# The first batch multiplies by W before the attention: two matrix products swapped, four buffers, and a longer unrolled head in a two-layer graph network

## The chip, the cores and the metric

The kernel runs on one core of a Trainium2 chip. The metric is the device time of one execution in microseconds (us). The engines of the core are named as in the profile: PE (TensorE, the matmuls), DVE (VectorE), ACT (ScalarE), POOL (GpSimd) and SP (SyncE, which here issues every DMA, transposes included). Each engine works through its own list of instructions in order; semaphores order them against each other.

## What is computed

x is 16 batches of 1024 rows by 512, adj a sparse 1024 by 1024 matrix of zeros and ones that all batches share.

```python
# layer 0
h = maximum(layernorm(x), 0)
hW = h @ W                                  # 1024 x 512
s1, s2 = hW @ a[:512], hW @ a[512:]
e = leaky_relu(s1[:, :, None] + s2[:, None, :], 0.2) * adj
att = softmax(e, axis=2)                    # 1024 x 1024
x = x + elu(att @ hW + beta * hW)
# layer 1
h = maximum(layernorm(x), 0)
x = x + (adj @ h) @ weight + bias
```

## The kernel before

A batch is cut into T = 8 row tiles of 128 rows (P = 128); a width of 512 is K = 4 blocks; half a batch is 4 tiles. Each fp32 operand of a product is split into two fp16 parts, `_hi` and `_lo`, and each product is three matmuls (hi by hi, hi by lo, lo by hi).

Per batch, layer 0 makes for each row tile n: the statistics of the layer norm (STATS0, DVE), the scale and shift (RSTD0 on POOL, SHIFT0 on DVE, for four tiles at a time), h0 (RELU0, ACT), its parts (H0_HI on ACT, H0_LO on POOL), and two dot products with the columns of W·a (DOTS, DVE), whose results PE spreads over the partitions of a PSUM bank (SPREAD, L824). Then for each row of the attention: SCORES (ACT), LEAKY and MASK (DVE), EXP (ACT), DIAGONAL (DVE, which adds beta on the diagonal), ROWS_HI (ACT), ROWS_LO (DVE), and TURN, two DMA transposes into `PT_hi` and `PT_lo`. The attention matrix is not normalised; the denominators come in at the end, as `z_rows`.

Since att @ (h @ W) = (att @ h) @ W, PE works in two steps. ATT makes (att @ h) transposed, in two halves of four column blocks with 24 matmuls each; it needs every tile of h0 and four turned row tiles. GT_HI (ACT) and GT_LO (DVE) move each block out of PSUM as `gT`. GW multiplies by W, 12 matmuls for a row tile. So a batch takes 96·2 + 48·2 = 288 matmuls. ELU_EXP, ELU and ADD_X follow, then layer 1: STATS1, RSTD1, SHIFT1, RELU1, H1_HI, H1_LO, then Y (128 matmuls, adj by h1, against the transposed `adjT`) and OUT (96 matmuls with the second weight). All four kinds of group use the same four PSUM banks `sums0..3`.

The order on every engine is written out by tables of slot numbers, one `Times` object for each kind of work. The first list is for the steady state; those behind it are for the first batches, counted from the start. An engine emits in order of slot. The tables for the start (LOAD_W, COLUMNS, SUM_W, W_HI, SUM_ADJ, ADJ_HI, TURN_ADJ and so on) set when the weights and adj are loaded, scaled, split and turned. In the kernel before, batches 0 and 1 have start lists, two iterations are written out, and a loop of 7 rounds with two batches each follows.

What stands in the code and is named below: W_in and w2_in (the fp32 weights) lie in the buffer of x1, so x of batch 0 is loaded twice: LOAD_X into `x_in` for the layer norm, and RELOAD_X into `x1` once the weights are split. h0, probs and rows have two buffers each. The largest entry of each weight comes from `pool.partition_all_reduce` (PEAKS, L496), and whether adj has a low part from a second one (PEAK_LOW, L502). Before the first ATT, PE spreads the eight column results of W·a.

## Time and profile before

| | us |
|---|---|
| median of 3 runs | 1906.02 (1903.26 to 1907.28) |
| the profiled execution, its own time | 1906.71 |
| its span in the profile | 1904.8 |
| PE busy | 1797.9 (94%) |
| DVE busy | 1454.4 (76%) |
| ACT busy | 1052.4 (55%) |
| POOL busy | 791.5 (42%) |

PE is busy in nearly all of the span, so what matters is where it isn't: in the first 98 us, in two short places up to 160 us, and at the end. A row of the timeline reads: start, duration, engine, line, operation, output <- input, count, and in brackets the idle time ahead and what ended it.

### The profile page before, as it was taken

What the parts mean: (1) busy time and instruction counts of PE and PEld (TensorE: products, weight loads), DVE (VectorE), ACT (ScalarE), POOL (GpSimd) and SP (SyncE); (2) the same over time, 40 slices, a digit from 0 to 9 for tenths busy, and PEclk for the clock granted to TensorE, in tenths of its full rate; (3) what the DMA queues carried; (4) which work ended last, traced back from release to release, by engine and by line L of the source; (5) the groups of instructions that cost most, each with busy time, mean ns of one, the idle gap of its engine ahead of it and who ended that gap; (6) DMA issues with size and microseconds to landing.
All of it is one profiled execution on the core that took longest, in us unless ns stands there. A gap on an engine that the chain in (4) does not pass through costs nothing.

```text
span 1904.8 us, 26506 instructions
## 1 busy us (share of the span) xinstructions
PE 1797.9 (94%) x8328; PEld 821.1 (43%) x8328; DVE 1454.4 (76%) x2454; ACT 1052.4 (55%) x1600; POOL 791.5 (42%) x650
## 2 busy tenths in 40 slices
PE   1099999999999999999999999999999999999989
PEld 0043444444444444444444444444444444444434
DVE  6886878877787878788787778878787887877332
ACT  6676465464656546465654646555565555655231
POOL 2214435353543535354352544435254443526042
PEclk9999999999999999999999999999999999999999
DMA  8675562563546355354635545463554646354311
GB/s 233 163 163 133 121 169 77 150 152 108 155 119 160 88 145 159 103 158 111 167 88 144 143 119 160 107 159 100 144 145 116 161 95 163 107 144 109 80 45 45
DMA packets 363924, 248.00 MB, mean 130 GB/s; under 512 B 295824, under 2 KB 295824, under 8 KB 363792
## 3 DMA queue, kind: packets, MB, share of 16 engines
q1 hardware_dynamic: 363792, 246.22, 49.7%
q8 instruction: 85, 1.39, 0.3%
q14 instruction: 47, 0.39, 0.1%
HBM read 141.30 MB, written 33.55 MB: 92 GB/s over the span
## 4 chain that ended last, share of the span: by engine, by line
PE 87%; issue 4%; DVE 2%; POOL 2%; ACT 1%; DMA 0%; DVEq 0%; ACTq 0%; SPq 0%; POOLq 0%
PE sums L858 64%; PE sums L864 11%; PE sums L870 11%; POOL x L508 1%; PE s_rows L824 1%; DVE stats_of L806 0%; DMA x_in<-in_x_dram 0%; POOL rstd L491 0%; DVE probs L777 0%; POOL h_lo L527 0%; DVE probs L783 0%; POOL h_lo L515 0%; POOL x L521 0%; DVE gT_lo L732 0%; DVE elu L737 0%
## 5 line engine op out<-in xcount | busy, mean ns | idle before, releaser
L858 PE MATMUL sums<-PT,h_hi 128*128 128x512 f16 x2048 | 611.0, 380 | 8.1 <-issue 8.0
L858 PE MATMUL sums<-PT,h_lo 128*128 128x512 f16 x1024 | 389.0, 380 | 0.0
L508 POOL TENSOR_TENSOR x<-x,elu 128x512 f32<-128x512 f32 x128 | 171.2, 1343 | 397.4 <-DVE elu L739 207.0
L527 POOL TENSOR_TENSOR h_lo<-h,h_hi 128x512 f16<-128x512 f32 x128 | 166.0, 1298 | 390.2 <-ACT h_hi L627 381.1
L858 PEld LDWEIGHTS sums<-PT,h_hi 128*128 128x128 f16 x2048 | 200.5, 98 | 251.3 <-issue 11.3
L864 PE MATMUL sums<-adjT_hi,h_hi 128*128 128x512 f16 x1024 | 243.4, 380 | 8.7 <-POOL h_lo L515 7.4
L870 PE MATMUL sums<-adjT_hi,h_lo 128*128 128x512 f16 x1024 | 243.1, 380 | 0.0
L515 POOL TENSOR_TENSOR h_lo<-h,h_hi 128x512 f16<-128x512 f32 x128 | 170.7, 1337 | 125.6 <-ACT h_hi L617 125.6
L858 PE MATMUL sums<-w_hi,gT_hi 128*128 128x512 f16 x512 | 195.2, 381 | 5.9 <-DVE gT_lo L732 5.9
L755 DVE SCALAR_TENSOR_TENSOR rows_lo<-probs,scale,rows_hi 128x1024 f16<-128x1024 f32 x128 | 168.0, 1312 | 40.5 <-ACT rows_hi L595 34.2
L858 PE MATMUL sums<-w_lo,gT_hi 128*128 128x512 f16 x512 | 195.1, 381 | 0.0
L858 PE MATMUL sums<-w_hi,gT_lo 128*128 128x512 f16 x512 | 195.1, 381 | 0.0
L858 PE MATMUL sums<-w_hi,yT_hi 128*128 128x512 f16 x512 | 194.0, 379 | 0.0
L858 PE MATMUL sums<-w_lo,yT_hi 128*128 128x512 f16 x512 | 194.0, 379 | 0.0
L858 PE MATMUL sums<-w_hi,yT_lo 128*128 128x512 f16 x512 | 194.0, 379 | 0.0
L621 ACT ACTIVATE h<-x,shift,rstd 128x512 f32<-128x512 f32 x128 | 103.3, 808 | 159.8 <-DVE shift L684 132.6
L632 ACT ACTIVATE h<-x_in,shift,rstd 128x512 f32<-128x512 f32 x128 | 101.8, 807 | 140.2 <-DVE s L802 72.1
L582 ACT ACTIVATE elu<-sums,z_rows 128x512 f32<-128x512 f32 x128 | 87.8, 686 | 164.2 <-PE sums L858 162.7
L777 DVE SCALAR_TENSOR_TENSOR probs<-s_rows,s,probs 128x1024 f32<-128x1024 f32 x128 | 163.8, 1280 | 13.9 <-ACT probs L611 12.2
L521 POOL TENSOR_TENSOR x<-x,bias_rows 128x512 f32<-128x512 f32 x128 | 172.1, 1358 | 0.0
L595 ACT ACTIVATE rows_hi<-probs,scale 128x1024 f16<-128x1024 f32 x128 | 145.9, 1140 | 35.0 <-DVE probs L763 35.0
L783 DVE CUSTOM_DVE_ANT_0 probs<-probs,adj_in 128x1024 f32<-128x1024 f32 x128 | 156.4, 1222 | 4.6
(93 smaller groups left out, 2549.0 us busy)
## 6 DMA issues: line engine op xcount, KB each, us to landing
adj_in<-in_adj_dram SPq DMA_DIRECT2D x128, 512.0 KB, 3.9
x_in<-in_x_dram SPq DMA_DIRECT2D x128, 256.0 KB, 3.8
x<-in_x_dram SPq DMA_DIRECT2D x128, 256.0 KB, 2.9
out_dram<-x SPq DMA_DIRECT2D x128, 256.0 KB, 2.3
h_hi<-in_adj_dram SPq DMA_DIRECT2D x4, 512.0 KB, 6.5
h_lo<-in_adj_dram SPq DMA_DIRECT2D x4, 512.0 KB, 7.6
PT<-rows_hi SPq DMA_TRANSPOSE x128, 3.4
PT<-rows_lo SPq DMA_TRANSPOSE x128, 3.2
```

The source lines that it names most:

```text
L508: pool.tensor_tensor(x1[:, n, :], x1[:, n, :], elu[:, n % 2, :], ALU.add).then_inc(x1_ready, 1)
L515: pool.tensor_tensor(h1_lo[:, n, :], h1[:, n % 2, :], h1_hi[:, n, :], ALU.subtract)\
L521: pool.tensor_tensor(x1[:, n, :], x1[:, n, :], bias_rows[:, :], ALU.add).then_inc(x1_bias_ready, 1)
L527: pool.tensor_tensor(h0_lo[:, b.parity, n, :], h0[:, n % 2, :], h0_hi[:, b.parity, n, :], ALU.subtract)\
L595: act.activation(rows_hi[:, n % 2, :], probs[:, n % 2, :], ACT.Copy, scale=p_scale)\
L621: act.activation(h1[:, n % 2, :], x1[:, n, :], ACT.Relu, bias=shift1[:, n:n + 1], scale=rstd1[:, n:n + 1]).then_inc(h1_ready, 1)
L755: dve.scalar_tensor_tensor(rows_lo[:, n % 2, :], probs[:, n % 2, :], p_scale, rows_hi[:, n % 2, :], ALU.mult, ALU.subtract).then_inc(rows_ ...
L777: dve.scalar_tensor_tensor(own, s2_rows[b.parity][:, :], s1[:, b.parity, n:n + 1], own, ALU.add, ALU.max)\
L783: dve.tensor_tensor_reduce(own, own, adj_in[:, n % 2, :], 1.0, -HUGE, ALU.mult, ALU.max, top[:, n:n + 1])\
L858: last = pe.matmul(bank, stationary, moving, start=(j == 0), stop=(j == len(pairs) - 1))
L864: pe.matmul(sums[d][:, :], h1_hi[:, j, cols], adjT_hi[:, j, rows], start=(start and j == tiles[0]), stop=False)
L870: last = pe.matmul(sums[d][:, :], h1_lo[:, j, cols], adjT_hi[:, j, rows], start=False, stop=(stop and j == tiles[-1]))
```

## The change

Batch 0 alone takes the products in the other order. `weights_first` is true for it: its ATT is now h·W, one row tile at a time, with 12 matmuls (96 in all), out of h0 turned by DMA (TURN_H0, two transposes of 128x512 a tile, put into halves of PT that the attention doesn't use yet). GT_HI and GT_LO write the result, scaled, over `h0_hi` and `h0_lo` of batch 0. Its GW is att·(hW), one row tile of the output at a time, with 24 matmuls (192 in all), and needs only its own turned row tile and all of hW. The count of matmuls is the same, 288.

With it come: x of batch 0 is loaded once, into x1, and its RELOAD_X falls away; the weights lie in `h0_hi`/`h0_lo` of batch 1, and ACT's pass for the peaks writes into gT_lo; batch 0 has four buffers for h0 (two of them h1's) and for probs (two of them gT's); both uses of partition_all_reduce are replaced by a PE spread and a DVE reduction; the scales of the two weights are made apart; four iterations are written out (HEAD = 4) with start lists for batches 0 to 3, and the loop has 6 rounds; `rows_turned` has a semaphore for each tile; and the first half of batch 0's Y starts with the first four tiles of h1, as only the last batch's did.

```diff
+HEAD = 4
+WEIGHTS_FIRST = 1
@@ the PE: groups
                 for n in tiles_at(ATT.of(b), time):
                     half, c = divmod(n, K)
                     cols, rows = slice(c * P, (c + 1) * P), slice(half * HALF, (half + 1) * HALF)
                     bank_free("att", b, half, c)
+                    if b.weights_first:
+                        pe.wait_ge(w_split, 1)
+                        pe.wait_ge(h0_turned[n], b.count(32, 32))
+                        turned_hi, turned_lo = (h0T_of(b, part, n) for part in range(2))
+                        products(sums[c][:, :], [
+                            pair for k in range(K) for pair in (
+                                (turned_hi[:, k, :], w_hi[:, k, :]),
+                                (turned_hi[:, k, :], w_lo[:, k, :]),
+                                (turned_lo[:, k, :], w_hi[:, k, :]))
+                        ]).then_inc(att_done, 1)
+                        continue
...
+                    if b.weights_first:
+                        mine = slice(n * P, (n + 1) * P)
+                        pe.wait_ge(gT_lo_ready, b.count(T, T))
+                        pe.wait_ge(rows_turned[n], b.count(32, 32))
+                        products(sums[n % 4][:, :], [
+                            pair for j in range(T) for pair in (
+                                (PT_hi[:, j, mine], h0_hi[:, b.parity, j, :]),
+                                (PT_hi[:, j, mine], h0_lo[:, b.parity, j, :]),
+                                (PT_lo[:, j, mine], h0_hi[:, b.parity, j, :]))
+                        ]).then_inc(gw_done, 1)
+                        continue
...
-                    early = b.last and half == 0
+                    early = (b.first or b.last) and half == 0
@@ SP
+                for n in tiles_at(TURN_H0[b.number] if b.weights_first else [], time + SLOTS * (b.number if b.weights_first else 0)):
...
+                    for part, rows in ((0, h0_hi), (1, h0_lo)):
+                        sp.dma_start_transpose(h0T_of(b, part, n), rows[:, b.parity, n, :]).then_inc(h0_turned[n], 16)
                 for n in tiles_at(LOAD_X.of(b), time):
-                    at_least(sp, h0_ready, b.count(T, n + 1 - 4))
-                    sp.dma_start(x_in[:, n % 4, :], tile_of(x, b, n)).then_inc(x_loaded[n % 4], 16)
+                    if b.first:
+                        sp.dma_start(x1[:, n, :], tile_of(x, b, n)).then_inc(x_reloaded[n], 16)
@@ ACT and DVE
+                    if b.weights_first:
+                        act.activation(h0_hi[:, b.parity, n, :], sums[c][:, :], ACT.Copy, scale=HW_SCALE).then_inc(gT_hi_ready, 1)
...
+                    if b.weights_first:
+                        dve.scalar_tensor_tensor(h0_lo[:, b.parity, n, :], sums[c][:, :], HW_SCALE, h0_hi[:, b.parity, n, :],
+                                                 ALU.mult, ALU.subtract).then_inc(gT_lo_ready, 1)
+                        continue
...
+            def peak_of(k, spread, count, bank):
+
+                dve.wait_ge(spread, count)
+                dve.tensor_reduce(peaks[:, k:k + 1], bank[:, (k % 2) * P:(k % 2 + 1) * P], AX.X, ALU.max).then_inc(peaks_ready, 1)
+                dve.wait_ge(peaks_ready, k + 1)
@@ POOL
-                    pool.partition_all_reduce(peaks[:, 0:2], peak[:, 0:2], P, ABSMAX).then_inc(peaks_ready, 1)
...
-                    pool.partition_all_reduce(peaks[:, 2:3], peak[:, 2:3], P, ABSMAX).then_inc(peaks_ready, 1)
```

How the order moves is seen best on the engines. First PE, from its first instruction. In these rows `s_rows` is the bank into which PE spreads a column (v_cols: W·a; peak: the largest entry; s: a row tile's dot products) and the `sums` groups are the products. Before:

```order
L824 MATMUL s_rows<-ident,v_cols 128x128 x8
L824 MATMUL s_rows<-ident,s 128x128 x12
L858 MATMUL sums<-PT,h_hi 128x512 x2
L858 MATMUL sums<-PT,h_lo 128x512
L858 MATMUL sums<-PT,h_hi 128x512 x2
```

After:

```order
L978 MATMUL s_rows<-ident,v_cols 128x128 x8
L978 MATMUL s_rows<-ident,peak 128x128 x2
L978 MATMUL s_rows<-ident,s 128x128 x2
L1008 MATMUL sums<-w_hi,PT 128x512
L1008 MATMUL sums<-w_lo,PT 128x512
L1008 MATMUL sums<-w_hi,PT 128x512 x2
```

The product with W (`w_hi`, and PT holding the turned h0) now stands behind two spread row tiles, where the attention product stood behind twelve.

Second, PE at the end of batch 0's layer 0. Before, the last product with W of batch 0 is followed by the attention of batch 1, and only behind half of that by Y of batch 0 (`adjT_hi`):

```order
L858 MATMUL sums<-w_lo,gT_hi 128x512
L858 MATMUL sums<-w_hi,gT_lo 128x512
L858 MATMUL sums<-PT,h_hi 128x512 x2
L858 MATMUL sums<-PT,h_lo 128x512
L858 MATMUL sums<-PT,h_hi 128x512 x2
```

After, the last attention group of batch 0 is followed by six spread tiles of batch 1 (one, the peak, then five), a register load, and then by Y of batch 0:

```order
L1008 MATMUL sums<-h_lo,PT 128x512
L1008 MATMUL sums<-h_hi,PT 128x512
L978 MATMUL s_rows<-ident,s 128x128
L978 MATMUL s_rows<-ident,peak 128x128
L978 MATMUL s_rows<-ident,s 128x128 x5
L996 TENSOR_LOAD inexact
L996 ISA x2
L1014 MATMUL sums<-adjT_hi,h_hi 128x512 x4
L1020 MATMUL sums<-adjT_hi,h_lo 128x512 x4
```

Batch 0 now goes through Y and OUT ahead of batch 1's attention, and Y stands behind the dot products of six tiles of batch 1.

Third, DVE behind the split of W (`w_lo`). Before, the split of adj and the dot products of batch 0 follow:

```order
L703 SCALAR_TENSOR_TENSOR w_lo<-x,scale,w_hi 128x2048
L718 SCALAR_TENSOR_TENSOR yT_lo<-h_hi,adj_scales,yT_hi 128x1024
L799 ISA junk,s<-h,v_rows 128x512
L799 ISA s 128x1
L802 ISA junk,s<-h,v_rows 128x512
```

After, behind the split of W (L851) and one pair of layer norm statistics, come the dot products of the third and fourth tile, and then DVE takes the first tile of h·W out of PSUM (L881):

```order
L950 ISA junk,s<-h,v_rows 128x512
L950 ISA s 128x1
L953 ISA junk,s<-h,v_rows 128x512
L953 ISA s 128x1
L960 BN_STATS stats_of<-x_in 128x6
L962 BN_AGGR mean<-stats_of 128x2
L950 ISA junk,s<-h,v_rows 128x512
L950 ISA s 128x1
L953 ISA junk,s<-h,v_rows 128x512
L953 ISA s 128x1
L832 SCALAR_TENSOR_TENSOR shift<-mean,rstd 128x4
L881 SCALAR_TENSOR_TENSOR h_lo<-sums,h_hi 128x512
```

Eight such L881 steps now stand among DVE's softmax work, each of which waits for PE and ACT.

## Rows read from the trace of the kernel before

**Rows 1.** The page: busy time, and the slices of PE and of its clock.

```profile
span 1904.8 us, 26506 instructions
...
PE 1797.9 (94%) x8328; PEld 821.1 (43%) x8328; DVE 1454.4 (76%) x2454; ACT 1052.4 (55%) x1600; POOL 791.5 (42%) x650
...
PE   1099999999999999999999999999999999999989
...
PEclk9999999999999999999999999999999999999999
```

**Rows 2.** What PE waited for, over the whole span.

```profile
PE s_rows L824 <- DVE s L802: 59.6, 12, 10.5
PE s_rows L824 <- DVE v_cols L694: 21.3, 8, 11.9
PE sums L858 <- issue: 8.0, 1, 8.0
...
PE sums L858 <- DVE gT_lo L732: 5.9, 2, 4.7
```

**Rows 3.** Timeline of PE, from the first attention matmul to 180 us.

```profile
98.40 1.01 PE L858 MATMUL sums<-PT,h_hi 128*128 128x512 f16 x2 [8.02 <-issue]
...
103.43 0.60 PE L858 MATMUL sums<-PT,h_hi 128*128 128x512 f16 x2
...
123.38 0.38 PE L858 MATMUL sums<-w_hi,gT_hi 128*128 128x512 f16 x1 [1.22 <-DVE gT_lo L732]
...
159.30 0.59 PE L858 MATMUL sums<-w_hi,gT_hi 128*128 128x512 f16 x1 [4.68 <-DVE gT_lo L732]
...
164.37 0.60 PE L858 MATMUL sums<-w_hi,gT_hi 128*128 128x512 f16 x1
...
172.37 0.59 PE L858 MATMUL sums<-PT,h_hi 128*128 128x512 f16 x2
...
179.27 0.38 PE L858 MATMUL sums<-PT,h_lo 128*128 128x512 f16 x1
```

**Rows 4.** Windows: busy of each engine, clock, DMA share, GB/s.

```profile
0.00:20.00 20.00, 2.35 (x5) 0.91 (x5) 7.28 (x25) 8.72 (x11) 1.10 (x8) 1.00 0.86 314
0.00:98.00 98.00, 9.47 (x20) 3.64 (x20) 74.32 (x163) 67.22 (x95) 22.36 (x30) 1.00 0.74 199
28.00:50.00 22.00, 2.52 (x6) 1.06 (x6) 19.19 (x38) 17.96 (x27) 7.09 (x6) 1.00 1.08 244
50.00:76.00 26.00, 2.23 (x5) 0.76 (x5) 20.62 (x44) 19.99 (x32) 7.41 (x7) 1.00 0.46 145
700.00:812.00 112.00, 112.00 (x525) 51.40 (x524) 90.66 (x152) 63.94 (x98) 49.60 (x40) 1.00 0.50 133
```

**Rows 5.** DVE's groups from 20 to 180 us: mean ns, idle, releaser.

```profile
L777 DVE SCALAR_TENSOR_TENSOR probs<-s_rows,s,probs 128x1024 f32<-128x1024 f32 x14 | 17.8, 1272 | 0.8 <-ACT probs L611 0.8
L755 DVE SCALAR_TENSOR_TENSOR rows_lo<-probs,scale,rows_hi 128x1024 f16<-128x1024 f32 x12 | 16.3, 1355 | 0.7 <-ACT rows_hi L595 0.5
L783 DVE CUSTOM_DVE_ANT_0 probs<-probs,adj_in 128x1024 f32<-128x1024 f32 x13 | 15.8, 1219 | 0.3
L802 DVE CUSTOM_DVE_ANT_0 junk<-h,v_rows 128x512 f16<-128x512 f32 x16 | 14.6, 910 | 0.6
L799 DVE CUSTOM_DVE_ANT_0 junk<-h,v_rows 128x512 f16<-128x512 f32 x16 | 11.0, 686 | 0.3
L806 DVE BATCH_NORM_STATS2 stats_of<-x_in 128x6 f32<-128x512 f32 x13 | 8.9, 686 | 7.7 <-DMA x_in<-in_x_dram 7.7
```

**Rows 6.** Timeline: ACT's pass for W's peak; DVE's split of W.

```profile
10.13 1.91 ACT L547 ACTIVATE PT<-x 128x2048 f16<-128x2048 f32 x1
...
25.42 2.35 DVE L703 SCALAR_TENSOR_TENSOR w_lo<-x,scale,w_hi 128x2048 f16<-128x2048 f32 x1
```

**Rows 7.** Timeline of POOL behind its two all-reduces.

```profile
22.26 0.19 POOL L488 TENSOR_SCALAR var<-mean 128x4 f32<-128x4 f32 x1 [7.44 <-issue]
...
153.39 1.15 POOL L527 TENSOR_TENSOR h_lo<-h,h_hi 128x512 f16<-128x512 f32 x1 [9.10 <-issue]
```

**Rows 8.** Timeline: batch 0's second shift1 on DVE, its last h1_lo on POOL.

```profile
180.76 0.16 DVE L684 SCALAR_TENSOR_TENSOR shift<-mean,rstd 128x4 f32<-128x4 f32 x1 [1.26 <-POOL rstd L491]
...
189.04 1.16 POOL L515 TENSOR_TENSOR h_lo<-h,h_hi 128x512 f16<-128x512 f32 x1
```

More of the change, by code:

```diff
@@ L195, in first, with weights_first, second, after_weights_first @@
         return isinstance(self.number, int) and self.number == 0
+    @property
+    def weights_first(self):
+        return isinstance(self.number, int) and self.number < WEIGHTS_FIRST
+    @property
+    def second(self):
+        return isinstance(self.number, int) and self.number == 1
+    def after_weights_first(self, back):
+        return isinstance(self.number, int) and 0 <= self.number - back < WEIGHTS_FIRST
     @property
@@ L219, in edge @@
         def edge(r):
-            batches = {s: b for s, b in live(0, r).items() if 0 <= b.offset < B}
-            return {-1: Batch(0, 1), **batches} if r == 0 else batches
-        for r in range(2):
-            iteration(edge(r))
+            return {s: b for s, b in live(0, r).items() if 0 <= b.offset < B}
+        for r in range(HEAD):
+            iteration({r - number: Batch(0, number) for number in range(HEAD) if r - number < STAGES})
         if before_loop:
             before_loop()
-        with eng.Fori(0, (B - 2) // 2) as pair:
-            for r in (2, 3):
+        with eng.Fori(0, (B - HEAD) // 2) as pair:
+            for r in (HEAD, HEAD + 1):
                 iteration(live(pair, r))
@@ L826, in _ @@
             pe.wait_ge(consts_ready, 3)
-            for k in range(2 * K):
-                pe.wait_ge(v_cols_ready, k + 1)
-                last = spread(s2_rows[0], k, v_cols[:, k:k + 1])
-            last.then_inc(v_spread, 1)
             low = []
@@ L934, in step, with start @@
                             pe.wait_ge(v_rows_ready, 1)
+                        if b.second:
+                            pe.wait_ge(peaks_ready, 2)
+                        if isinstance(b.number, int) and b.number == 2:
+                            pe.wait_ge(inexact_ready, 1)
                     spread(s2_rows[b.parity], n, s2[:, b.parity, n:n + 1]).then_inc(s2_spread, 1)
+            def start(time):
+                for k in tiles_at(PEAKS, time):
+                    pe.wait_ge(w_summed, k + 1)
+                    at_least(pe, peaks_ready, k)
+                    spread(s2_rows[1], k, peak[:, k:k + 1]).then_inc(peak_spread, 1)
+                for _ in tiles_at(COLUMNS_SPREAD, time):
+                    for k in range(2 * K):
+                        pe.wait_ge(v_cols_ready, k + 1)
+                        last = spread(s2_rows[0], k, v_cols[:, k:k + 1])
+                    last.then_inc(v_spread, 1)
+                for _ in tiles_at(PEAK_LOW, time):
+                    pe.wait_ge(peak_ready, 1)
+                    pe.wait_ge(leaky_ready, T)
+                    spread(s2_rows[0], 0, peak[:, 2:3]).then_inc(low_spread, 1)
             def iteration(batches):
@@ L940, in iteration @@
                         group(batches[stage], SLOTS * stage + slot)
+                        if batches[stage].first:
+                            start(SLOTS * stage + slot)
                     for stage in sorted(batches, reverse=True):
```

329 lines of the change are left out of this document (175 added, 154 removed), and 90 rows, old and new, of tables (ADD_X, ATT, DIAGONAL, DOTS).

## The prediction

> **What bounds the kernel now.** I read the page first. PE is busy for 1797.9 of 1904.8 us, and its slices are full from the third to the last but one; only the first slice is nearly empty [rows 1]. So nothing on another engine counts unless it lets PE start work sooner, or takes work away from it. Then PE's waits, to see what the missing 107 us are: 59.6 + 21.3 + 8.0 us lie ahead of the first product, behind DVE's dot products, W·a, and an issue gap in which PE's next instruction waits for turned rows; 5.9 us lie behind DVE's gT_lo [rows 2]. Then the timeline of PE for the places: the first product starts at 98.40 us; there are short waits at 123.38 (1.22) and 159.30 (4.68), the whole rest follows almost without a gap [rows 3]. Then the windows: in the first 98 us DVE is busy for 74.32 us, of which 7.28 in the first 20. So from 20 to 98 it works 67.0 of 78 us, and is the engine that the first product waits for [rows 4]. In the steady state PE is busy for 112.00 of 112 us and DVE for 90.66 [rows 4].
>
> This gives a simple ruler. The number of matmuls in products is 8192 before and after (288 + 128 + 96 in a batch), and behind the start PE runs without a pause. So the change is worth what it advances a fixed amount of finished PE work. I take 320 matmuls: batch 0's 288 and 32 more. Before, they are done at 179.27 us: batch 0 ends at 172.37, and 32 more take 6.9 us, 0.216 us each [rows 3].
>
> **When the change has 320 matmuls done.** They are now batch 0's 288 and the first 32 of its Y (four banks, four tiles of h1 each, hi and lo). By PE's order these 32 stand behind the spread of six tiles of batch 1, so behind DVE's dot products of them. I follow DVE.
>
> *Start of the split of W.* It starts at 25.42 us before [rows 6]. Loads now bring five tiles of x (1.3 MB) and a (0.5 MB) ahead of or between W's parts: W's last part has 3.9 MB up to and with it, before 2.1 MB. The first 20 us move 314 GB/s [rows 4], so this costs (3.9 - 2.1)/0.314 = 5.7 us. Against it stands POOL's all-reduce, on the way from ACT's pass (10.13) to w_hi: POOL shows 7.44 us without an instruction behind it [rows 6, 7]; the spread and the reduction that replace it are some 0.5 us each. If all of the hole were gained the split would start at 23.7, if none at 31.1. ACT now does three tiles of h0 first, so I take half: 27, and 29.3 at its end with 2.35 us.
>
> *DVE from there to the sixth tile of batch 1.* In DVE's order of the change I count: eight softmax rows of leaky 1.27, mask 1.22 + 0.08, diagonal 0.36 and rows_lo 1.36, 4.29 each, 34.3 us; twelve pairs of dot products of 0.69 + 0.91 + 0.16, 21.1 us; 17 layer norm statistics of 0.69 + 0.18, 14.8 us; eight ELU pairs of 1.40, 11.2 us; eight h0_lo out of PSUM of 0.74, 5.9 us; eight splits of adj of 1.28, 10.2 us; the split of the second weight 2.35; 25 small ones of 0.17, 4.3 us. Sum 104.1 us [rows 5]; the forms without a row there are the same instructions as in the kernel before, with their means in that view. Their spans overlap by about 0.08 us each, some 8 us in all: 96 us of DVE.
>
> *What DVE waits for beyond that.* First, the first tile of h·W: DVE reaches it 5 us behind the split, at 34.3; PE has 12 matmuls to do, at the lower clock. The first product before shows what that is: 12 matmuls from 98.40 to 103.43, 0.42 us each, and 0.216 afterwards [rows 3]. So 29.5 + 5.0 + 0.7 for ACT = 35.5, a wait of 1 to 2 us; I take 1.5. The seven others stand among longer DVE work; nothing. Second, loads and other engines: before, DVE was idle 11 us from 20 to 98, 7.7 of it for tiles of x that came late behind transposes [rows 4, 5]. Batch 0's x now comes first, so that part falls, but the L881 steps, the four banks and the second order of transposes are new. I take 6; bounds 0 and 11.
>
> So the sixth tile's dot products end at 29.3 + 96 + 1.5 + 6 = 132.8 us. PE then has 32 matmuls, and since its last attention group is over by about 117 it has sat idle: 5.0 us for the first 12, 4.3 for 20 more [rows 3], with 0.5 for the spread and the register load. 320 are done at **142.6 us**, the price of the lower clock included.
>
> *What could hold Y instead.* The rest of Y needs all of h1. Its second shift1 comes 7.5 us of DVE ahead of the sixth tile, at 125.3. From there to the last h1_lo took 180.76 to 190.20 before, 9.4 us [rows 8]. ACT and POOL now have four tiles of batch 1's h0 in between, 3 us more: 137.7. That is hidden under the 32 matmuls.
>
> **After that.** Gain so far 179.3 - 142.6 = 36.7 us. To be given back: before, batch 1's products came between Y and OUT, which hides each hand-over of gT. Now GW of batch 1 stands twice directly behind its own ATT. The two such places of before cost 1.2 (1.9 with the spreads) and 4.7 us [rows 3], the latter with POOL's second hole of 9.10 us in the chain, which is gone [rows 7]: I take 3 each, 6 us; bounds 2.5 and 9.5. For bank and operand waits of three more batches in new lists, 2 us. The batches behind, the loop and the end keep their order. Net 36.7 - 8 = 28.7 us of gain. The profiled execution took 1906.71, so 1878.0; the median is 0.7 below it, so 1877.3. I say **1878 us**.
>
> The x that isn't loaded twice saves 8 loads of 0.26 MB, hidden before; the four buffers for h0 and probs are what lets DVE's order run as densely as I counted, and have no term of their own. Code for four iterations instead of two costs nothing that a row shows: PE's 2 iterations and 7 rounds ran without a gap.
>
> **A price weighed.** A transpose of 128x512 is half of those shown. The steady window has a DMA share of 0.50, 56 us of the queues; its 10.5 MB of loads and stores (40 of them), at the 314 GB/s that a share of 0.86 moved, so 365 at full share, are 29 us; that leaves 1.7 us for each of the 16 transposes [rows 4]. The 16 new half ones cost 14 us of DMA. The Trainium skill (DMA: Bandwidth & Descriptors, Latency and other measured facts) gives DMA transposes an effective 261 GB/s, by which one of 0.26 MB would take 1.0 us and the new ones 8 us in all. By either, the sum stays, since DVE is the later one.
>
> **The rivals.**
> *Cold PE.* The groups of batch 0 are short and each waits for DVE or a transpose, so PE might stay at the lower clock through all of them. For it: 0.42 against 0.216 us right after the wait at 98.40, and again for 5 us after the 4.68 us wait at 159.30 [rows 3]. The last four attention groups, 96 matmuls, would then take 20 us more, and ELU, h1 and Y follow them: 1898 us. Against it: these four stand directly behind one another. The Trainium skill (TensorE: Matmul & The Clock Gate, HAM oscillation — how this bites in real kernels) says that bursts with waits between them are throttled anew each time, which speaks for this rival. Chance 0.10.
> *DVE loses more to waits.* Each L881 is a point where DVE stops for PE, and ACT's work stands between. With 11 us of other waits, the split at 31, and 5 for the L881 steps, Y comes some 13 us later: 1891. Chance 0.15.
> *Transposes bound, and it is slower.* Y of batch 0 needs all 16 transposes of adj. Before, they had until about 190 us; now until 133. Up to the last of them the queues have 32 full transposes (54 us), 16 half ones (14) and 15 MB of loads (41), 109 us. The windows show shares of 1.08 and of 0.46 [rows 4]. At 0.82 they are through at 134, no delay; at 0.74, the mean up to 98 before, at 148 and the kernel at 1893. To eat the 28.7 us they must end at 162, a share of 0.68; from 166 (0.66) on the kernel is slower, 1912 at 0.65. For it: SP issues all in one order, and a transpose that waits for DVE holds the adj behind it. Against it: the low shares of before come from DMAs that nobody asked for yet, since DVE was the later one. Chance 0.07, a little over half of it slower than before.
> *It doesn't do what it says*: the start is advanced and the idle time comes back in batches 1 to 3, where DVE has to catch up, as its steady 90.66 of 112 us leave 21 us a batch. Within 0.2% of before, 1906. Chance 0.03.
> *All goes well*: no other waits, split at 24, hand-overs 1.5: 1864. Chance 0.10.
>
> **The numbers.** The main case has 0.55, with 1870 to 1886 as its own range. 1866 to 1892 holds it, most of the case with more DVE waits and half of the good one. A difference under 0.2% (3.8 us) can't be told from none here. Faster 0.92, same 0.03, slower 0.05.
>
> **What would show it.** The first product with W near 30 us (step one); eight L881 steps with idle time ahead of at most 3 us in sum, but the first; the first Y matmul near 133 us, released by DVE's dot products; the rest of Y without a wait for POOL; PE's idle time in all near 80 us against 107; two waits for gT_lo in batch 1 of about 3 us. The forecast is wrong if Y waits for transposes or h1_lo, if PE's clock stays low beyond the first group, or if PE waits for DVE between 200 and 400 us.

## The result, and the profile after

| | before | after |
|---|---|---|
| median, us | 1905.14 (4 runs) | 1893.49 (4 runs, 1891.61 to 1894.95) |
| ratio | | 0.9938, 95% interval 0.9921 to 0.9955 |
| span of the profiled execution, us | 1904.8 | 1889.8 |

The change makes the kernel faster by 11.7 us (0.6%); 28 were forecast, and 1893.5 lies outside the range. The profiled execution of after is the fastest of its four, so its traces differ by 15.0 us where the medians differ by 11.7.

The page of after, busy times and the slices that answer to [rows 1]:

```profile
span 1889.8 us, 26195 instructions
...
PE 1805.7 (96%) x8331; PEld 822.8 (44%) x8331; DVE 1455.7 (77%) x2461; ACT 1049.8 (56%) x1600; POOL 787.5 (42%) x648
...
PE   4749999999999999999999999999999999999989
...
PEclk9889999999999999999999999999999999999999
```

PE is idle for 84.1 us (1889.8 - 1805.7), near the 80 forecast, and 22.8 less than before. Only 15.0 of them are gained, since PE's busy time rose by 7.8: a matmul at the lower clock counts as busy for longer, and the granted clock is 0.85 of full speed in the stretch from 30.4 to 144.0 shown below. The first slice is no longer empty, but the second and third are not full. PE's waits, answering to [rows 2]: in total, times, longest.

```profile
PE s_rows L978 <- DVE s L953: 29.9, 10, 10.7
PE s_rows L978 <- DVE v_cols L842: 15.1, 8, 9.9
...
PE sums L1008 <- DVE h_lo L881: 6.5, 1, 6.5
PE sums L1008 <- DVE gT_lo L884: 5.7, 2, 4.4
```

The 59.6 us that PE waited for DVE's dot products are 29.9 now, 19.3 of them between the last attention group of batch 0 and its Y, most of the rest ahead of 49 us. PE's timeline there and behind it, answering to [rows 3]:

```profile
134.02 0.47 PE L978 MATMUL s_rows<-ident,s 128*128 128x128 f32 x1 [10.69 <-DVE s L953]
136.57 0.47 PE L978 MATMUL s_rows<-ident,s 128*128 128x128 f32 x1 [2.07 <-DVE s L953]
141.78 0.47 PE L978 MATMUL s_rows<-ident,s 128*128 128x128 f32 x1 [4.74 <-DVE s L953]
144.07 0.48 PE L978 MATMUL s_rows<-ident,s 128*128 128x128 f32 x1 [1.82 <-DVE s L953]
145.37 1.86 PE L1014 MATMUL sums<-adjT_hi,h_hi 128*128 128x512 f16 x4 [0.82 <-POOL h_lo L645]
...
154.90 1.03 PE L1014 MATMUL sums<-adjT_hi,h_hi 128*128 128x512 f16 x4
...
219.10 0.38 PE L1008 MATMUL sums<-w_hi,gT_hi 128*128 128x512 f16 x1 [1.22 <-DVE gT_lo L884]
...
256.79 0.58 PE L1008 MATMUL sums<-w_hi,gT_hi 128*128 128x512 f16 x1 [4.45 <-DVE gT_lo L884]
257.16 0.63 PE L1008 MATMUL sums<-w_lo,gT_hi 128*128 128x512 f16 x1
```

The row of 145.37 names `h_lo`, but the fourth h1_lo, which Y needs, was there at 132.6. What stands between the last spread and Y on PE is the load of a register, and the same 0.82 us are there in e12_no_early below, where Y needs all of h1. Y of batch 0 starts at 145.37 instead of 133, and 320 product matmuls are done at 154.90 instead of 142.6. Before they were done at 179.27, so 24.4 us are gained there, and 15.0 are left at the end. Windows of after, columns as in [rows 4]; the first is the stretch from the end of W's split (30.4) to the end of the sixth tile's dot products (144.0), which I call DVE's path below:

```profile
30.40:144.00 113.60, 73.71 (x300) 31.36 (x300) 101.46 (x183) 84.60 (x129) 39.86 (x35) 0.85 0.71 161
60.00:100.00 40.00, 28.89 (x114) 11.86 (x113) 34.13 (x47) 30.87 (x49) 1.76 (x2) 0.87 1.11 241
```

DVE's path is 113.6 us, forecast 103.5: busy for 101.5 (forecast 96), idle for 12.1 (forecast 7.5). What DVE waited for in it (total, times, longest):

```profile
DVE probs L934 <- DMA adj_in<-in_adj_dram: 3.1, 1, 3.1
DVE rows_lo L907 <- ACT rows_hi L726: 1.8, 2, 0.9
DVE junk L950 <- ACT h L771: 1.4, 2, 0.9
DVE shift L832 <- POOL rstd L627: 1.1, 2, 0.9
DVE h_lo L881 <- ACT h_hi L706: 0.9, 1, 0.9
```

The first two, and the DMA share of 1.11 from 60 to 100 us (the slowest stretch before had 1.08 for 22 us, [rows 4]), point to the DMA engines; ACT's rows_hi themselves wait 4.5 us on the path for turned rows. The busy part is told by pairs of rows, DVE's and POOL's at the same time:

```profile
95.80 0.43 DVE L889 TENSOR_SCALAR elu<-elu 128x512 f32<-128x512 f32 x1 [0.33 <-ACT elu L713]
...
97.19 1.49 DVE L889 TENSOR_SCALAR elu<-elu 128x512 f32<-128x512 f32 x1
...
97.09 1.30 POOL L638 TENSOR_TENSOR x<-x,elu 128x512 f32<-128x512 f32 x1 [47.36 <-DVE elu L891]
```

The same instruction takes 0.43 us with POOL idle, and 1.49 when it begins inside an ADD_X of POOL: it ends 0.29 us behind it.

Two more rows, DVE's second shift1 of batch 0 and POOL's last h1_lo, answer to [rows 8]:

```profile
131.51 1.11 DVE L832 SCALAR_TENSOR_TENSOR shift<-mean,rstd 128x4 f32<-128x4 f32 x1 [0.24 <-POOL rstd L627]
...
143.63 1.39 POOL L645 TENSOR_TENSOR h_lo<-h,h_hi 128x512 f16<-128x512 f32 x1 [0.90 <-ACT h_hi L751]
```

### The profile page after: what moved, and what is told of

Read it like the earlier page. It is cut to its first block, busy times and chain, and to the rows that moved or that the text cites. A ratio compares the mean times of both kernels' runs of the same rounds, so it can differ in the third digit from the quotient of the medians.

```text
span 1889.8 us, 26195 instructions
## 1 busy us (share of the span) xinstructions
PE 1805.7 (96%) x8331; PEld 822.8 (44%) x8331; DVE 1455.7 (77%) x2461; ACT 1049.8 (56%) x1600; POOL 787.5 (42%) x648
## 4 chain that ended last, share of the span: by engine, by line
PE 87%; DVE 3%; POOL 1%; issue 1%; ACT 0%; DVEq 0%; ACTq 0%; POOLq 0%
PE sums L1008 64%; PE sums L1014 12%; PE sums L1020 12%; PE s_rows L978 1%; POOL x L638 0%; DVE probs L928 0%; DVE stats_of L960 0%; DVE gT_lo L884 0%; DVE probs L934 0%; DVE elu L889 0%; POOL h_lo L645 0%; DVE rows_lo L907 0%; DVE junk L953 0%; DVE stats_of L939 0%; DVE elu L891 0%
## 5 line engine op out<-in xcount | busy, mean ns | idle before, releaser
L1008 PE MATMUL sums<-PT,h_hi 128*128 128x512 f16 x1920 | 571.1, 379 | 0.0
L1008 PE MATMUL sums<-PT,h_lo 128*128 128x512 f16 x960 | 363.8, 379 | 0.0
L1008 PEld LDWEIGHTS sums<-PT,h_hi 128*128 128x128 f16 x1920 | 187.6, 98 | 226.6 <-issue 0.7
L907 DVE SCALAR_TENSOR_TENSOR rows_lo<-probs,scale,rows_hi 128x1024 f16<-128x1024 f32 x124 | 162.0, 1307 | 37.5 <-ACT rows_hi L726 31.4
L1008 PE MATMUL sums<-w_hi,gT_hi 128*128 128x512 f16 x480 | 182.6, 380 | 5.7 <-DVE gT_lo L884 5.7
L1008 PE MATMUL sums<-w_lo,gT_hi 128*128 128x512 f16 x480 | 182.5, 380 | 0.0
L1008 PE MATMUL sums<-w_hi,gT_lo 128*128 128x512 f16 x480 | 182.4, 380 | 0.0
L928 DVE SCALAR_TENSOR_TENSOR probs<-s_rows,s,probs 128x1024 f32<-128x1024 f32 x124 | 158.5, 1279 | 17.6 <-ACT probs L742 16.1
L771 ACT ACTIVATE h<-x_in,shift,rstd 128x512 f32<-128x512 f32 x120 | 95.7, 807 | 126.1 <-DVE s L953 61.8
L1014 PEld LDWEIGHTS sums<-adjT_hi,h_hi 128*128 128x128 f16 x1024 | 100.5, 98 | 128.3 <-POOL h_lo L645 9.0
```

The costliest lines, as they stand in the source:

```text
L771: act.activation(h0_of(b, n), x1[:, n, :] if b.first else x_in[:, n % 4, :], ACT.Relu, bias=shift0[:, n:n + 1], scale=rstd0[:, n:n + 1]).t ...
L907: dve.scalar_tensor_tensor(rows_lo[:, n % 2, :], probs_of(b, n), p_scale, rows_hi[:, n % 2, :], ALU.mult, ALU.subtract).then_inc(rows_lo_r ...
L928: dve.scalar_tensor_tensor(own, s2_rows[b.parity][:, :], s1[:, b.parity, n:n + 1], own, ALU.add, ALU.max)\
L1008: last = pe.matmul(bank, stationary, moving, start=(j == 0), stop=(j == len(pairs) - 1))
L1014: pe.matmul(sums[d][:, :], h1_hi[:, j, cols], adjT_hi[:, j, rows], start=(start and j == tiles[0]), stop=False)
```

## Experiments

Each group ran on one chip beside the kernel before (1904.95 to 1905.56 us there). Medians, with the ratio to before in brackets; after has 1893.49 (0.9938). An interval is about 0.0015 to each side, so 3 us; smaller steps are read in the traces. DVE's path, its busy and idle parts and Y's start are from each run's own trace:

| run | us | DVE path | busy | idle | first Y |
|---|---|---|---|---|---|
| after | 1893.5 (0.9938) | 113.6 | 101.5 | 12.1 | 145.4 |
| e12_no_early | 1894.9 (0.9950) | 116.2 | 100.6 | 15.5 | 148.9 |
| e13_warm | 1892.5 (0.9936) | 116.2 | 100.8 | 15.5 | 148.4 |
| e5_handover | 1894.5 (0.9945) | 113.9 | 101.4 | 12.5 | 146.0 |
| e4_adj_order | 1894.9 (0.9944) | 114.4 | 101.5 | 13.0 | 147.6 |
| e7_pool_queue | 1895.2 (0.9953) | 114.9 | 101.4 | 13.5 | 149.3 |
| e7b_act_queue | 1893.0 (0.9941) | 111.2 | 101.5 | 9.7 | 145.4 |
| e2_no_adj_low | 1890.1 (0.9914) | 109.5 | 101.1 | 8.4 | 143.0 |
| e14_low_later | 1890.2 (0.9926) | 110.9 | 101.2 | 9.7 | 144.0 |
| e3_small_add | 1891.5 (0.9921) | 110.5 | 96.1 | 14.4 | 143.4 |
| e16_add_by_dve | 1894.5 (0.9942) | 114.5 | 101.7 | 12.8 | 147.7 |
| e11_low_and_add | 1885.1 (0.9901) | 103.9 | 95.8 | 8.1 | 136.1 |
| e1_y_first | 1888.1 (0.9901) | 114.5 | 101.5 | 13.0 | 134.1 |
| e10_h1_tail | 1887.9 (0.9912) | 118.5 | 101.7 | 16.7 | 135.7 |
| e6_h1_first | 1888.9 (0.9911) | 119.6 | 102.8 | 16.8 | 132.9 |
| e15_first_and_later | 1883.3 (0.9884) | 110.5 | 101.3 | 9.1 | 131.4 |
| e17_all | 1884.3 (0.9899) | 111.6 | 101.5 | 10.1 | 131.8 |

The first four have one and the same order up to the spreads ahead of Y: their path scatters from 113.6 to 116.2, and nearly all of the scatter is idle time. The ends of W's split scatter too, from 30.4 (after, the earliest) to 32.3 us, and 33.1 with the loads on POOL's queue.

Two marks on DVE divide the path, the start of the first ROWS_LO (59.25 in after) and that of the eighth (103.42):

| traces | first to eighth ROWS_LO | eighth ROWS_LO to the sixth tile |
|---|---|---|
| after | 44.2 | 40.6 |
| e12, e13, e5, e1, e4, e7, e7b | 42.3 to 46.9 | 40.6 in each |
| e2 (no low transposes) | 39.6 | 40.6 |
| e14, e15 (low transposes later) | 39.3, 39.1 | 42.6, 42.6 |
| e3 (narrow adds) | 44.1 | 37.4 |
| e11 (no low transposes, narrow adds) | 38.4 | 37.4 |

So the second part comes out the same to 0.05 us in all traces whose edits leave it alone, and the scatter of one order from trace to trace lies ahead of it, mostly in one wait of DVE for adj_in: 3.1 us in after, 5.6 in e12_no_early. The groups below are best read by these two columns.

**Where Y stands: e1_y_first.**

```diff
-SPREAD ... [1050, 1210, 1212, 1214, 1232, 1260, 1352, 1354],
+SPREAD ... [1284, 1285, 1286, 1287, 1288, 1289, 1352, 1354],
```

> The changed kernel, with the spreads of batch 1's first six tiles moved behind the first group of Y of batch 0. It computes the same. Theory 1 (place): the first Y is late only because it stands behind dot products that DVE does last; then it starts when the fourth h1_lo is there, near 133 us instead of 145.4, its 32 matmuls end near 142, the rest of Y waits to 145 for the last h1_lo, and 320 product matmuls are done at 142 to 143 instead of 154.9. Half or more of it stays: 1883 to 1886 us, against 1893.5. Rival 1 (batch 1 follows DVE anyway): what Y gains comes back as waits of batch 1's attention for turned rows, at 175 to 290 us, and the time stays within 2 us of 1893.5.

PE's timeline of e1_y_first:

```profile
134.13 1.89 PE L1014 MATMUL sums<-adjT_hi,h_hi 128*128 128x512 f16 x4 [9.44 <-POOL h_lo L645]
...
142.94 1.03 PE L1020 MATMUL sums<-adjT_hi,h_lo 128*128 128x512 f16 x4
146.57 1.89 PE L1014 MATMUL sums<-adjT_hi,h_hi 128*128 128x512 f16 x4 [2.60 <-POOL h_lo L645]
```

Theory 1 holds for the place: 320 matmuls are done at 143.8, 11.1 us earlier, though DVE's path is no shorter. Its time was missed: 5.4 us of the 11.1 stay in the median, not half or more, and 1888.1 lies above 1883 to 1886. In the trace 5.1 are left at Y of batch 1 (284.5). The stop ahead of 146.6 takes 2.6 us and eight matmuls at 0.43 us behind it 1.7, the six spreads that now follow 0.7, and the matmuls behind the hand-over of 4.45 us, slower for longer than in after, 0.9. Rival 1 is not what takes them: PE has no wait for turned rows from 175 to 290 us.

**The early start alone: e12_no_early.**

```diff
-early = (b.first or b.last) and half == 0
+early = b.last and half == 0
```

> The changed kernel in which Y of batch 0 is not split: its first half waits for all eight h1_lo. It computes the same. Theory 1 says that behind six spreads the early start is worth nothing, since the last h1_lo was there at 145.0 and the first Y starts at 145.4: Y of batch 1 within 0.5 us of 289.6, the time within 1 us of 1893.5. If the early start hides something (rival), 2 us or more are lost.

Y begins in the same way, with the same 0.82 us behind the last spread, and from Y's start to batch 1's first GW it is 73.3 us against 73.7 in after. (Y of batch 1 starts at 292.5 and not at 289.6, since the path in this trace is 2.6 us longer and its split ended 1.0 later.) This part of the change is worth nothing where it stands; in e1 it is what moves Y.

**The DMA engines: e2_no_adj_low, e4_adj_order, e7_pool_queue, e7b_act_queue.** e2 leaves the loop over the low parts out of TURN_ADJ and halves the counts that wait for it; e4 is two numbers:

```diff
-LOAD_ADJ ... [62, 83, 463, 502, 551, 610, 662, 692],
+LOAD_ADJ ... [62, 83, 463, 502, 551, 579, 634, 692],
```

> The changed kernel without the eight transposes of adj's low parts, which are all zero for this adj and are not read. Theory 2 (SP's queue): SP issues DMAs without a pause from 53.8 to 101 us, a transpose holds it for 1.2 to 3.1 us, and the loads of adj rows and the turned rows behind it are late; without eight of them DVE's wait of 3.1 us for adj_in and ACT's waits for turned rows (about 5 us in sum) go, the sixth tile's dot products end 4 to 6 us before 143.9, and the time is 1887 to 1890 us. Rival 2 (these waits lie beside other ones): DVE's work behind 105 us sets Y, less than 1.5 us is gained: 1892 to 1894.

> The changed kernel, with two loads of adj rows for batch 0's sixth and seventh row (LOAD_ADJ) moved ahead of the transposes and the stage load that stand before them in SP's order. It computes the same. Theory 2 says that the wait of 3.1 us on DVE at 76.8 is SP's order and nothing else: it falls below 0.5, and all of DVE behind it moves by 2 to 3 us: Y at 142.5 to 143.5 and 1890.5 to 1892 us. Rival: the turned rows behind these loads are later instead, the wait comes back ahead of rows_lo or the elu steps, and Y stays within 1 us of 145.4: 1893 to 1894.

The queue runs move these lines to POOL's (ACT's) list:

```diff
+at_least(pool, masked_ready, b.count(T, n + 1 - 2))
+pool.dma_start(adj_in[:, n % 2, :], adj[n * P:(n + 1) * P, :]).then_inc(adj_first[n % 2], 16)
```

> The changed kernel, with the eight loads of adj rows for batch 0 issued by POOL instead of SP. It computes the same. Theory 2a (SP's time to issue): SP has 0.3 to 0.6 us of issue less for each of eight and nobody stands ahead of these loads, so DVE's wait of 3.1 us for adj_in goes and the transposes are a little earlier: Y near 142, 1890 to 1891.5 us. Theory 2b (the 16 DMA engines, at a share of 1.07 from 60 to 85 us): the same bytes and transposes take as long by any queue, the wait only changes its place, Y within 1 us of 145.4 and 1893 to 1894.5.

> The same as the run with POOL's queue, but issued by ACT, each load right behind the EXP that frees its buffer. Theory 2a: as there, 1890 to 1891.5 us. Theory 2b: 1893 to 1894.5 us, and later than that if the issue itself costs ACT much.

In e4 and on POOL's queue the wait for adj_in is gone and others take its place. For e7_pool_queue (DVE, 30 to 150 us):

```profile
DVE rows_lo L911 <- ACT rows_hi L730: 4.0, 2, 3.4
DVE gT_hi L932 <- ACT gT_hi L746: 1.7, 1, 1.7
```

So it isn't SP's time to issue these loads, nor their order: somebody else waits. Less DMA work helps: with the low transposes out the idle time is 8.4 us, and the time, 1890.1, lies at the edge of what was expected. On ACT's queue the path was 2.4 us shorter, but W's split ended 2.4 us later, and the median is after's within 1 us; I don't read a gain into one trace. Of the two theories 2b fits. One rival is left that no run separates from it: a low transpose holds SP's list for 2.0 to 2.7 us in after from 54 to 95 us, and the turned rows stand behind it. To take it out relieves the 16 engines and SP's list at once (between 50 and 103 us SP stands without an issue for 12 us in e2, for 3.5 in after). What speaks for the engines is e7, where SP's list is hardly freer without its eight loads (5.0 us): transposes there hold it for up to 4.6 us each.

**Less, or later: e14_low_later.**

```diff
+TURN_LOW = [893, 894, 895, 896, 933, 962, 991, 1016]
...
+for n in tiles_at(TURN_LOW, time):
+    sp.wait_ge(adj_lo_ready, n + 1)
+    sp.dma_start_transpose(adjT_lo[:, :, n * P:(n + 1) * P], adj_rows_lo[:, n % 4, :])\
+        .then_inc(low_turned[n % 4], 16)
```

> The changed kernel, with the transposes of adj's low parts issued apart from the high ones: those of the first four tiles behind the last turned row of batch 0, near 101 us, instead of between 54 and 95 us. It computes the same. If the load on the DMA engines between 60 and 105 us is what costs DVE its waits, this does what leaving out the low parts did (DVE from w_lo to the sixth tile's dot products 109.5 us, against 113.6 to 116.2 in four runs of the same order): 109 to 111 us, Y near 143 and 1889 to 1891 us. If the load as a whole counts and not where it lies, the transposes at 101 to 109 hold the adj work behind them, and the path stays at 113 to 116.

It does nearly what leaving them out did: the path is 110.9 against 109.5, and Y starts at 144.0, a little later than the 143 expected. The rival is right in part, since the later transposes cost 2.0 us behind the eighth ROWS_LO, where DVE now waits 1.8 us for one of them. The gain ahead of it shows between two rows of DVE, the fifth and the eighth ROWS_LO, first in after, then in e14_low_later:

```profile
82.95 1.28 DVE L907 SCALAR_TENSOR_TENSOR rows_lo<-probs,scale,rows_hi 128x1024 f16<-128x1024 f32 x1
...
103.42 1.27 DVE L907 SCALAR_TENSOR_TENSOR rows_lo<-gT_lo,scale,rows_hi 128x1024 f16<-128x1024 f32 x1
```

```profile
82.35 1.28 DVE L913 SCALAR_TENSOR_TENSOR rows_lo<-probs,scale,rows_hi 128x1024 f16<-128x1024 f32 x1
...
99.90 1.27 DVE L913 SCALAR_TENSOR_TENSOR rows_lo<-gT_lo,scale,rows_hi 128x1024 f16<-128x1024 f32 x1
```

That is 20.5 us against 17.6, and 17.6 in e2, e15 and e17 as well; the traces with the transposes in place and full adds have 20.3 to 21.4, but for e7_pool_queue (18.9), which had waited more ahead of it. The windows of 60 to 100 us, first of e2_no_adj_low:

```profile
60.00:100.00 40.00, 32.04 (x136) 13.72 (x135) 38.12 (x56) 35.52 (x56) 3.79 (x4) 0.91 1.08 239
```

And of e14_low_later:

```profile
60.00:100.00 40.00, 32.18 (x137) 13.81 (x136) 38.38 (x56) 34.69 (x54) 3.78 (x4) 0.91 1.04 231
```

DVE is busy for 38.1 and 38.4 of these 40 us, against 34.1 in after. The DMA share stays over 1.0, because the work behind moves up: DVE passes 56 instructions there in both instead of 47. It is the transposes in that stretch, four of them.

**POOL beside DVE: e3_small_add, e16_add_by_dve.**

```diff
-pool.tensor_tensor(x1[:, n, :], x1[:, n, :], elu[:, n % 2, :], ALU.add)
+width = 1 if b.first else C
+pool.tensor_tensor(x1[:, n, 0:width], x1[:, n, 0:width], elu[:, n % 2, 0:width], ALU.add)
```

> The changed kernel, in which POOL adds only the first of 512 columns of each tile in the eight ADD_X of batch 0 (the other columns of elu are left out of batch 0's output), so that POOL is free for some 11 us between 97 and 129 us. Theory 3 (DVE is stretched beside POOL): the elu steps of 1.49 us fall to 0.42, DVE is busy 5 us less between 30 and 144 us, and Y starts at 139 to 141: 1888 to 1890 us. Rival 3 (the stretches are covered by waits that follow them): Y within 1.5 us of 145.4 and the time 1892 to 1894.

```diff
+if b.first:
+    dve.wait_ge(elu_ready, n + 1)
+    dve.tensor_tensor(x1[:, n, :], x1[:, n, :], own, ALU.add).then_inc(x1_ready, 1)
```

> The changed kernel, in which DVE itself adds elu to x in batch 0, instead of POOL. It computes the same. If DVE's stretched durations are the price of POOL working at the same time, DVE's work without the eight adds is 96 us as without ADD_X, and the adds put 8 times 0.7 to 1.2 us back: busy 102 to 105, path 115 to 118, time 1893 to 1896. If the hop to POOL and back was what the chain waited for, the path is 110 to 112 in spite of the adds, and the time is 1890 to 1891.5.

The window of DVE's path in e3_small_add:

```profile
31.50:142.00 110.50, 75.72 (x300) 32.02 (x300) 96.14 (x183) 84.81 (x129) 31.26 (x35) 0.85 0.75 166
```

The same 183 instructions of DVE as in after take 96.1 us instead of 101.5, with POOL busy 8.6 us less. The elu step, first in after, then in e3_small_add:

```profile
L889 DVE TENSOR_SCALAR elu<-elu 128x512 f32<-128x512 f32 x8 | 7.5, 932 | 0.3 <-ACT elu L713 0.3
```

```profile
L890 DVE TENSOR_SCALAR elu<-elu 128x512 f32<-128x512 f32 x8 | 4.1, 512 | 0.3 <-ACT elu L714 0.3
```

With the adds on DVE, its eight adds take 5.6 us (0.70 each) and the rest 96.1: what POOL's adds cost DVE is what doing them itself costs. The hop to POOL and back was no separate cost. Theory 3 holds for the busy time. Its time of 1888 to 1890 and its Y at 139 to 141 were missed: 1891.5 and 143.4. In the trace the gain behind the eighth ROWS_LO is 3.2 us (37.4 against 40.6), but its idle part, 14.4 with 4.1 in the wait for adj_in, is a high one. Why the median of five executions keeps only 2.0 us isn't shown.

**Both: e11_low_and_add.**

> The changed kernel with both cuts of before: without the eight transposes of adj's low parts (all zero here, not read), and POOL adding only the first of 512 columns in batch 0's ADD_X (so batch 0's output lacks most of elu). If the load of the DMA engines and the stretching of DVE beside POOL are two separate parts of what made Y late, they add up: 2.4 + 2.0 us, first Y near 141.0 and Y of batch 1 near 285.2. If both only shift one and the same wait, Y starts no earlier than 142.5.

```profile
30.80:134.70 103.90, 72.03 (x300) 31.04 (x300) 95.78 (x183) 84.12 (x129) 31.27 (x35) 0.86 0.68 156
```

The path is 103.9 us, busy 95.8 and idle 8.1. They add up: Y starts at 136.1 and its successor in batch 1 at 280.4, where 141.0 and 285.2 were expected. It is 9.7 us of path by the traces, of which e2 alone has 4.1 and e3 alone 3.1, and 8.4 us of median, against 3.4 and 2.0. The excess of some 3 us is no more than an interval, and e3's trace had its high idle part.

**The low clock: e13_warm.**

```diff
+def idle_matmuls(count):
+    for _ in range(count):
+        pe.matmul(s2_rows[0][:, C:2 * C], w_hi[:, 0, 0:P], w_hi[:, 1, :], start=True, stop=True)
...
+if b.second:
+    idle_matmuls({2: 40, 3: 8, 4: 18, 5: 6}.get(n, 0))
```

> The changed kernel with 72 matmuls of no use between the spreads ahead of Y of batch 0, so that PE doesn't stand still from 123 to 145 us; they go to a PSUM bank that nobody reads then, and the output is the same. The first 20 or so of Y's matmuls took 0.43 us each instead of 0.216; if that is the price of the stop, the first 32 end in 6.9 instead of 9.5 us, and Y of batch 1 starts 2 to 2.5 us before 289.6: 1891 to 1892 us. If the added matmuls delay the spreads, or the clock stays low in spite of them, it is at 289.6 or later.

PE's timeline of e13_warm, where after had 1.86 and 1.91 us for the same four matmuls:

```profile
148.37 1.02 PE L1014 MATMUL sums<-adjT_hi,h_hi 128*128 128x512 f16 x4 [1.00 <-POOL h_lo L645]
149.23 1.03 PE L1020 MATMUL sums<-adjT_hi,h_lo 128*128 128x512 f16 x4
```

From Y's start to batch 1's first GW it is 71.1 us instead of 73.7: the low clock costs 2.6 us there, as priced (9.5 - 6.9). Y starts 3 us later in this trace by the scatter of the path, and the median shows 1 us of gain, within its interval.

**The second hand-over: e5_handover.**

```diff
-GT_HI ... 2096, 2196, 2226, 2252],    GT_LO ... 2164, 2253, 2262, 2269],
+GT_HI ... 2096, 2196, 2226, 2230],    GT_LO ... 2164, 2216, 2228, 2229],
```

> The changed kernel, with batch 1's last GT_HI ahead of one EXP on ACT, and its last three GT_LO ahead of one MASK and one LEAKY on DVE. It computes the same. Theory 4 (what is given back behind Y is the second hand-over of batch 1): PE's wait of 4.45 us at 256.8 falls to about 2.2, and with a shorter stop the nine matmuls at 0.43 us behind it (1.9 us lost) may go too: 2 to 4 us, 1889.5 to 1891.5 us. Rival: the delayed MASK, LEAKY and EXP belong to batch 2's rows, which are then late for its attention, and nothing is gained: 1893 to 1895.

PE's timeline of e5_handover:

```profile
255.92 0.38 PE L1008 MATMUL sums<-w_hi,gT_hi 128*128 128x512 f16 x1 [2.63 <-DVE gT_lo L884]
267.28 0.32 PE L978 MATMUL s_rows<-ident,s 128*128 128x128 f32 x1 [3.43 <-DVE s L953]
```

The wait falls from 4.45 to 2.63 us and the clock stays high behind it, and 11 us later PE waits 3.43 us for dot products that were ready in after. From Y of batch 0 to Y of batch 1 it is 146.4 us instead of 144.2. The rival is right: DVE has no slack here, and the hand-over's price is DVE's work.

**More of h1 ahead: e6_h1_first, e10_h1_tail.** Both are e1 with other slot numbers; the core of e10's:

```diff
-RELU1 ... 1132, 1155, 1204, 1244],   H1_HI ... 1223, 1256],   H1_LO ... 1192, 1231, 1259, 1270],
+RELU1 ... 1132, 1155, 1194, 1197],   H1_HI ... 1195, 1198],   H1_LO ... 1182, 1184, 1205, 1206],
```

> The kernel with Y ahead of the spreads (e1), and batch 1's layer norm, ReLU and dot products on DVE, ACT and POOL moved from between batch 0's ELU and h1 steps to behind them where they stood ahead. It computes the same. Theory 5 (batch 0's ELU steps and h1 wait for batch 1's work that stands among them in the orders): the last product with hW ends near 120.7, so the last ELU can end near 123, the fourth h1_lo comes at 127 to 130 and the last at 135 to 138, against 134.1 and 146.5 in e1; 320 product matmuls are done at 138 to 141, and the time is 1881 to 1885 us. Rival (batch 1's rows bound it now): the dot products come later, scores of batch 1 start no earlier, and its attention waits for turned rows; time within 2 us of e1, 1886 to 1890.

> The kernel with Y ahead of the spreads (e1), and only the second half of batch 0's h1 put ahead of neighbours of batch 1: the last two RELU1 and H1_HI ahead of the fifth and sixth RELU0 on ACT, the fifth H1_LO ahead of RSTD0 on POOL. It computes the same. If the 2.15 us that ACT stops for batch 1's shift0 ahead of RELU1 is what makes the last h1_lo late in e1, it comes 2.5 to 3 us earlier, near 143.7, PE neither waits 2.6 us nor loses 1.7 us to the lower clock again, and Y of batch 1 starts at 280 to 281 instead of 284.5: 1883.5 to 1885.5 us. Rival (the DVE bound seen when all of batch 1's steps were moved): dot products of batch 1 come later and PE waits for them behind the first Y groups, less than 1.5 us is gained.

PE's timeline of e6_h1_first:

```profile
143.92 1.04 PE L1014 MATMUL sums<-adjT_hi,h_hi 128*128 128x512 f16 x4 [2.00 <-POOL h_lo L645]
148.75 0.32 PE L978 MATMUL s_rows<-ident,s 128*128 128x128 f32 x1 [2.49 <-DVE s L953]
151.87 0.47 PE L978 MATMUL s_rows<-ident,s 128*128 128x128 f32 x1 [2.80 <-DVE s L953]
```

The last h1_lo comes 2.6 us earlier and the clock stays high at 143.9, but DVE's path is 5 us longer, and PE now waits 5.3 us for the dot products. In e10 the same: 1.33 us for h1, then 1.88 and 2.19 for dot products. Both times are e1's. Theory 5 falls in time: it moves the wait.

**What beats both: e15_first_and_later, e17_all.** e15 is e1's line with e14's edit, e17 has e16's adds too.

> Both mends that leave the result whole: Y of batch 0 ahead of the spreads, and the low transposes later. If place and DMA load are separate, their gains add: 1888.1 less 3 to 4, so 1884 to 1885.5 us, with Y at 130 to 132. If Y then waits for the later low transposes, which have to be there before its first product, it starts no earlier than 134 and the time is 1887 to 1889.

> Y ahead of the spreads, the low transposes later, and the adds on DVE, together. It computes the same. If the ELU steps are a chain through DVE, POOL and ACT once the DMA engines no longer hold it, this is the best of all, 1880 to 1883 us, with the fourth h1_lo at 125 to 128; if the adds only load DVE, it is 1 to 3 us behind the version without them: 1885 to 1888.

PE's timeline of e15_first_and_later:

```profile
131.40 1.89 PE L1022 MATMUL sums<-adjT_hi,h_hi 128*128 128x512 f16 x4 [9.29 <-POOL h_lo L650]
...
139.44 1.03 PE L1028 MATMUL sums<-adjT_hi,h_lo 128*128 128x512 f16 x4
143.83 1.04 PE L1022 MATMUL sums<-adjT_hi,h_hi 128*128 128x512 f16 x4 [3.36 <-POOL h_lo L650]
```

1883.3 us, 0.9884 (0.9868 to 0.9900): 10 us ahead of after and 22 ahead of before, with the same result. Place and DMA load are separate, 5.4 and 3.3 us, with 1.5 more together, which is within the intervals. The adds on DVE bring nothing more (1884.3, between the two forecasts).

## Why the forecast was wrong, step by step

**The start, nearly right.** The first product with W was forecast near 30 us and started at 30.49; W's split ended at 30.4 (29.3). That trace is the earliest: in the fourteen runs whose edits all lie behind it the split ends at 30.8 to 32.3, so it starts at 28.4 to 30.0, within the bounds of 23.7 and 31.1 but late in them.

**DVE from there, 96 us: the step that failed first.** The busy part took 101.5 us. The count of instructions was nearly right (180 by my list, 183 in the window, one pair of statistics more). Their durations sum to 111.2 us, not 104.1, and overlap by 9.8, not 8. Missed was that a duration from before holds only beside the same neighbours. I priced the ELU pair at 1.40 us; in after the two means are 0.93 and 0.75. POOL's ADD_X of batch 0 falls between DVE's ELU steps, scales and dot products, and makes them wait: 5.4 us (e3_small_add). That the same instructions take 95.8 and 96.1 us with narrow adds, just the 96 of the forecast, is luck in part. POOL's other work stretches DVE there too (dot products 1.2 us over my price, five shifts 2.0), my ELU pair already had some of POOL's adds in it (0.65 us for a step that takes 0.42 alone), and the overlap was set too low. The Trainium skill (SBUF — State Buffer, SBUF: two separate sides) has the rule that was wanted: DVE, in a mode that takes both ports or with two inputs from SBUF, and GpSimd exclude each other on one port pair for a whole instruction. The trace agrees, 1.49 us against 0.43 for one and the same elu step; no row shows which mode the step runs in.

**Other waits, 6 us with bounds 0 and 11: the second step that failed.** With the 1.5 for hW's first tile 7.5 was counted; 12.1 was measured, and 12.5 to 15.5 in runs of the same order. The first L881 was right (0.90 us, and the other seven without a wait). The rest of the gap is DMA work: 5.3 us in the waits for adj_in and turned rows, and 3.7 us less idle time without the low transposes (whether by the engines or by SP's list is open, as said above). I had weighed the transposes, but as a total of 109 us that is over by 134, and asked only whether the last one is in time. The load isn't even: it is over 1.0 from 60 to 100 us, where DVE waits for loads of adj and ACT for turned rows. The price of 1.7 us for a full transpose isn't contradicted: four of them out of that stretch gave 2.7 to 4.1 us of path against after (e14, e2), and 4 to 5.5 against the mean of the four runs of one order, 115.

**Sum.** 1.1 for the start, 5.5 busy and 4.6 idle make 144.0 for the sixth tile instead of 132.8. PE took 10.9 us from there instead of 9.8. So 320 matmuls were done 12.3 us late, and with 1.4 more given back than forecast (9.4 for 8) this is the 13.6 us by which the profiled execution, 1891.6, missed its 1878.0. With less DMA work and narrow adds together (e11) the sixth tile is there at 134.7, from a split that ended at 30.8.

**What could hold Y instead, right by luck.** The last h1_lo came at 145.0 and not at 137.7, 0.35 us ahead of Y's first product, so nothing showed. From the second shift1 to it I had 12.4 us, and it took 13.5; but shift1 came at 131.5 and not at 125.3. Had Y started at 133 as forecast, its 32 matmuls would have been over at 142.6 and PE would have waited 2.4 us: in e1_y_first, where Y starts at 134.1, it waits 2.6. The larger point I passed over: Y needed only the fourth h1_lo (132.6) and stood behind the sixth tile's dot products by its place alone.

**Given back, nearly right.** 8 us were forecast, 9.4 measured: hand-overs of 1.22 and 4.45 (forecast 3 each), 1.5 for eight matmuls at up to 0.43 us behind the second, 1.19 for a dot product.

**The rivals.** The one closest is DVE that loses more to waits (1891, with the split at 31 and 13 us lost); it took the waits at L881 for the place, and they came to 0.9 us. Cold PE didn't happen in the way described: the last four attention groups ran at the high clock (0.216 us a matmul from 97 to 118 us), and the clock fell where PE stood still for 10 us ahead of Y, which was in the sum. The transposes did bind, not at their last one but in the middle.

**Size.** Of the 24.4 us gained at 320 matmuls the profiled pair keeps 15.0 and the medians 11.7. Seven runs with the order of after up to Y, or near it, show its first Y at 145.4 to 149.3, so the profiled execution is one of the early ones; by its own time it is 1.9 us ahead of the median.

## What to carry to other kernels

A duration from the trace is the price of an instruction beside its neighbours of then: when a change brings GpSimd's work next to VectorE's, price the pair again. Sum the DMA work over the stretch in which each transfer is waited for, not up to the last one. And when a group waits, look at what it needs and at what stands ahead of it on its engine: here the place was worth more than any wait that was shortened.
